# Value products of both images in a row, in every second slot of an attention kernel

## The edit

TensorE's list for all pairs but the last: instead of one P step in each slot, odd slots hold two, those of both images of a head pair, and even slots none. PE_LAST, the list of the last pair, and the lists of the other engines stay. The transfer of `split` to `turned` now waits itself until the value products that read the same slot of `turned` are done, and ScalarE's first write into a slot of `split` waits for the transfer out of it rather than for the value products.

```diff
--- before.py
+++ after.py
@@ -55,18 +55,18 @@
 
 
 PE_ORDER = (
-    each("S", 0, 0) + each("P", 1, 10) + each("Z", 2, 5) + each("V", 0, 0) + each("K", 0, 1)
-    + each("S", 0, 1) + each("P", 1, 11) + each("G", -1, 1) + each("V", 0, 1) + each("G", -1, 2) + each("Y", 1, 0)
-    + each("S", 0, 2) + each("P", 0, 0) + each("K", 0, 2) + each("Y", 1, 1) + each("Z", 1, 0)
-    + each("S", 0, 3) + each("P", 0, 1) + each("Y", 1, 2) + each("Z", 1, 1) + each("V", 0, 2)
-    + each("S", 0, 4) + each("P", 0, 2) + each("Z", 1, 2) + each("K", 0, 3) + each("Q", -1, 0)
-    + each("S", 0, 5) + each("P", 0, 3) + each("V", 0, 3) + each("Q", -1, 1)
-    + each("S", 0, 6) + each("P", 0, 4) + each("K", 0, 4) + each("Q", -1, 2)
-    + each("S", 0, 7) + each("P", 0, 5) + each("V", 0, 4) + each("Q", -1, 3)
-    + each("S", 0, 8) + each("P", 0, 6) + each("G", -2, 0) + each("Q", -1, 4, 5)
-    + each("S", 0, 9) + each("P", 0, 7) + each("K", 0, 5) + each("R", -1, 0) + each("Y", 1, 3) + each("R", -1, 1)
-    + each("S", 0, 10) + each("P", 0, 8) + each("R", -1, 2, 3, 4) + each("V", 0, 5) + each("Y", 1, 4) + each("Z", 1, 3)
-    + each("S", 0, 11) + each("P", 0, 9) + each("K", -1, 0) + each("Y", 1, 5) + each("Z", 1, 4))
+    each("S", 0, 0) + each("Z", 2, 5) + each("V", 0, 0) + each("K", 0, 1)
+    + each("S", 0, 1) + each("P", 1, 10, 11) + each("G", -1, 1) + each("V", 0, 1) + each("G", -1, 2) + each("Y", 1, 0)
+    + each("S", 0, 2) + each("K", 0, 2) + each("Y", 1, 1) + each("Z", 1, 0)
+    + each("S", 0, 3) + each("P", 0, 0, 1) + each("Y", 1, 2) + each("Z", 1, 1) + each("V", 0, 2)
+    + each("S", 0, 4) + each("Z", 1, 2) + each("K", 0, 3) + each("Q", -1, 0)
+    + each("S", 0, 5) + each("P", 0, 2, 3) + each("V", 0, 3) + each("Q", -1, 1)
+    + each("S", 0, 6) + each("K", 0, 4) + each("Q", -1, 2)
+    + each("S", 0, 7) + each("P", 0, 4, 5) + each("V", 0, 4) + each("Q", -1, 3)
+    + each("S", 0, 8) + each("G", -2, 0) + each("Q", -1, 4, 5)
+    + each("S", 0, 9) + each("P", 0, 6, 7) + each("K", 0, 5) + each("R", -1, 0) + each("Y", 1, 3) + each("R", -1, 1)
+    + each("S", 0, 10) + each("R", -1, 2, 3, 4) + each("V", 0, 5) + each("Y", 1, 4) + each("Z", 1, 3)
+    + each("S", 0, 11) + each("P", 0, 8, 9) + each("K", -1, 0) + each("Y", 1, 5) + each("Z", 1, 4))
 
 
 def soft(u):
@@ -691,6 +691,7 @@
                                            v_split[:, k % 2].rearrange("d a b k -> d (a b k)")).then_inc(v_in[k % 2], 16)
                 elif kind == "T":
                     wait(sp, split_made, 12 * p + k + 1)
+                    wait(sp, pv_done, 12 * p + k - 1)
                     sp.sem_inc(sp_go, 1)
                     sp.dma_start_transpose(turned[:, k % 2].rearrange("p a b c d r -> p (a b c d) r"),
                                            split[:, k % 2].rearrange("r a b c d k -> r (a b c d k)")
@@ -891,7 +892,7 @@
                     wait(act, row_inv_made, 12 * p + k + 1)
                     if p == 0 and k == 0:
                         act.wait_ge(split_zeroed, 1)
-                    wait(act, pv_done, 12 * p + k - 1)
+                    wait(act, turned_in[k % 2], 96 * p + 16 * (k // 2))
                     for half in range(2):
                         last = A.activation(split[0:HALF, k % 2, 0, 0, half, :, 0:HALF],
                                             prob[:, 0, half, :].rearrange("p (a k) -> p a k", a=2),
```

## The program it belongs to

```python
qkv = x @ qkv_w.T + qkv_b            # plus low-rank terms on q and v
attn = einsum('bqd,bkd->bqk', q * scale, k) + rel_h + rel_w   # 196 x 196 per image and head
attn = softmax(attn)
out = einsum('bqk,bkd->bqd', attn, v)
y = x_in + out @ proj_w.T + proj_b
```

## Baseline

| | us |
|---|---|
| time, median of 3 (3285.56 to 3288.53) | 3287.11 |
| profiled execution's own time | 3287.48 |
| its span in the trace | 3285.6 |
| TensorE matmuls busy | 3200.6 (97%) |
| VectorE busy | 2749.9 (84%) |
| ScalarE busy | 2125.3 (65%) |
| value products L792 busy (4608 matmuls) | 268.3 |
| packets of the main DMA queue, share of 16 engines | 59.9% |

### Its profile

One profiled execution on the slowest core, in us unless ns is written; L12 is line 12 of the kernel. 1 busy time (PEld: TensorE's weight loads), 2 busy tenths in 40 slices (PEclk: granted clock), 3 DMA queues, 4 the chain that ended last, 5 costly groups with the idle time before them and its releaser, 6 DMA issues.

```text
span 3285.6 us, 78572 instructions
## 1 busy us (share of the span) xinstructions
PE 3200.6 (97%) x31280; PEld 1995.8 (61%) x31280; DVE 2749.9 (84%) x5490; ACT 2125.3 (65%) x5491; POOL 35.2 (1%) x65
## 2 busy tenths in 40 slices
PE   6789999999999999999999999999999999999999
PEld 3456666666666666666666666666666666666665
DVE  8688888888888888888888888888888888888875
ACT  2566666666666666666666666666666666666664
POOL 1000000000000000000000000000000000000000
PEclk6899999999999999999999999999999999999999
DMA  4156776666766666676656776666776666676656
GB/s 148 43 106 127 147 142 122 119 124 131 144 142 124 121 123 131 140 142 127 121 125 128 142 142 130 121 118 133 138 145 131 118 120 133 134 145 137 116 108 126
DMA packets 1265503, 420.09 MB, mean 128 GB/s; under 512 B 1092754, under 2 KB 1245026, under 8 KB 1265138
## 3 DMA queue, kind: packets, MB, share of 16 engines
q1 hardware_dynamic: 1248898, 376.49, 59.9%
q10 hardware_dynamic: 16240, 38.58, 4.0%
HBM read 86.60 MB, written 38.54 MB: 38 GB/s over the span
## 4 chain that ended last, share of the span: by engine, by line
PE 66%; DVE 21%; ACT 7%; issue 2%; DMA 0%; SPq 0%
PE ring L735 35%; PE ring L802 14%; PE score L778 6%; DVE split L995 5%; PE o_ps L792 5%; ACT prob L886 5%; DVE sums L1021 3%; PE ring L757 3%; DVE row_max L973 3%; PE ring L826 2%; DVE split L987 1%; DVE rel_sb L966 1%; DVE k_lo L940 1%; DVE v_split L948 1%; DVE x_sb L1045 1%
## 5 line engine op out<-in xcount | busy, mean ns | idle before, releaser
L735 PE MATMUL ring<-xn,w_hi 128*128 128x392 f16 x6912 | 1712.5, 329 | 4.5 <-PEq L284 4.2
L735 PE MATMUL ring<-xn,w_lo 128*128 128x392 f16 x3456 | 1133.3, 328 | 0.0
L886 ACT ACTIVATE prob<-score,neg_max,exp_scale 98x196 f32<-98x196 f32 x1536 | 769.8, 510 | 306.0 <-DVE neg_max L977 302.8
L735 PEld LDWEIGHTS ring<-xn,w_hi 128*128 128x128 f16 x6912 | 643.0, 96 | 474.1 <-issue 10.0
L995 DVE SCALAR_TENSOR_TENSOR split<-prob,row_inv,split 98x196 f16<-98x196 f32 x1536 | 545.7, 418 | 9.0
L973 DVE TENSOR_REDUCE row_max<-score 98x4 f32<-98x784 f32 x384 | 372.2, 969 | 167.5 <-PE score L778 167.4
L735 PEld LDWEIGHTS ring<-xn,w_lo 128*128 128x128 f16 x3456 | 331.7, 96 | 243.8 <-issue 2.5
L802 PE MATMUL ring<-o_hi,w_hi 128*128 128x392 f16 x1116 | 368.0, 330 | 0.0
L802 PE MATMUL ring<-o_hi,w_lo 128*128 128x392 f16 x1116 | 367.1, 329 | 0.0
L802 PE MATMUL ring<-o_lo,w_hi 128*128 128x392 f16 x1116 | 367.1, 329 | 0.0
L896 ACT ACTIVATE split<-prob,row_inv 98x196 f16<-98x196 f32 x768 | 310.7, 455 | 72.6 <-DVE row_inv L981 71.8
(11 more groups left out here) (152 smaller groups left out, 4531.3 us busy)
## 6 DMA issues: line engine op xcount, KB each, us to landing
x_sb<-in_x ACTq DMA_DIRECT2D x32, 1176.0 KB
y_sb<-in_x SPq DMA_DIRECT2D x186, 196.0 KB
out<-y_sb SPq DMA_DIRECT2D x186, 196.0 KB
rel_q<-rel_sb SPq DMA_DIRECT2D x128, 122.5 KB, 2.3
stage<-in_L_conv_qkv_w SPq DMA_DIRECT2D x3, 2304.0 KB, 19.0
turned<-split SPq DMA_TRANSPOSE x384, 4.2
rel_q<-rel_sb SPq DMA_DIRECT2D x128, 24.5 KB, 2.2
v_tok<-v_split SPq DMA_TRANSPOSE x192, 3.7
```

The source lines that it names most:

```text
L735: last = T.matmul(ring[:, bank, 0:NT], w[:, c, 128 * j:128 * j + 128], xn[:, par, xx, :, c, 0:HALF], start=(c == 0 and part == 0), stop=(c ...
L886: last = A.activation(prob[:, head, half, :], score[0:HALF, head, TOK * half:TOK * half + TOK], ACT.Exp, bias=neg_max[:, k % 2, i:i + 1], ...
```

## A guess before measuring

The prediction took TensorE's sequence to set the pace where the change acts, with VectorE running ahead. Seams saved 19 us (186 x 0.10), less 1 us given back, giving 3269 us, range 3257 to 3285.

## Timing with the edit

The kernel needs nearly the same time, 0.4% less.

| | before | after |
|---|---|---|
| time, median us (lowest to highest, 6 runs each) | 3286.89 (3285.34 to 3288.53) | 3273.93 (3272.01 to 3277.41) |
| ratio of after to before, 95% interval | | 0.996 (0.995 to 0.997) |
| span of the profiled execution, us | 3285.6 | 3275.6 |

The kernel became 13 us faster.

The account below looks back on a forecast made before the run.

Parts of the forecast that it names:

- TensorE sets the pace where the change acts: At the scores: matmuls waited 19.5 us in all, VectorE 167.5 us for scores, so only TensorE's sequence counts.
- A seam costs 0.09 to 0.10 us, and 186 of them give 19 us: TensorE's passages between kinds of block: 0.10 us saved per two slots, six times in each of 31 pairs, 19 us.
- Late transposes, short even slots and longer odd ones together give back 1 us: Delayed transposes, even slots 0.63 us shorter, ScalarE and VectorE waiting half a microsecond longer in odd slots: 1 us lost.
- Transposes of even units start 1 or 2 us later, harmlessly: They wait for the next slot's value products: 1 or 2 us delay, while the products reading them come a slot later.
- The way to the other side, exponentials too late for the next scores: In 186 short slots, scores would wait 0.25 us: 46 us, less 19 saved, giving 3314 us; slower had chance 0.07.

## Looking back

### Why the prediction was right, and where it was off

The forecast was 3269 us (3257 to 3285), from 19 us of saved seams less 1 us given back. The kernel took 3273.9 us against 3286.9: faster, by 13 us. The direction and its reason held, and the time lies well inside the range; the term for what is given back did not hold, and that the sum came within 5 us is partly luck, as errors of up to 13 us in it had opposite signs.

"Shortest" below is the shortest case of a slot in a trace, "waits" is what 30 pairs of images have above it (time at a lower clock included), a seam is the passage of TensorE from one kind of block to another, and a unit is the work of one slot.

The main cause of the measured outcome: with the value products of both images in a row, TensorE makes six passages fewer per pair of images from one kind of block to another, each worth 0.12 us. The shortest slots of a pair add up to 96.68 us instead of 97.25, 17.1 us less in 30 pairs. The value products of even units are also asked for later, which ended waits of 12.9 us in slots 0 and 1. New waits took the larger part of this back, above all 11.4 us more for one sum of VectorE in slot 8, to which TensorE came sooner because the value product in front of it was gone; all in all waits grew by 7.1 us, and the traces differ by 10.0 us. With that sum moved ahead into VectorE's idle time, and nothing else changed, the kernel took 3257.7 us.

**TensorE sets the pace where the change acts.** Only partly. It was read from the scores, which waited 19.5 us in all; that shows who leads at the scores, and not at the steps between them. But from slot 11 to slot 1 and in slots 8 and 9 of the kernel before VectorE sets the pace: with the statistics matmul moved off its 8.0 us wait, that kernel took 3286.1 us, as long as before, since 10.0 us of waits appeared one slot later. With only the last head pair's products put in a row it took 3287.4 us, also unchanged: most of the product's wait in slot 0 was gone (6.3 us to 1.2), but TensorE waited longer for VectorE's diagonal in slot 1 (9.0 us against 6.9) and its transposes waited for ScalarE.

**A seam costs 0.09 to 0.10 us, and 186 of them give 19 us.** Right in kind and a little low. Two single blocks took 1.26 us and the double one 1.14, a saving of 0.12, and the passage that no row of before showed, from scores to full matmuls, is 0.18 us from start to start, like that to value products. When the doubled blocks were taken apart again (with the statistics matmul moved), the shortest slots grew by 0.74 us per pair, 22.2 us in 30 pairs, or 0.12 per seam. The time grew by 11.3 us only (3258.5 to 3269.8), because waits shrank from 21.1 to 9.0 us. Against the kernel before the saving is 0.57 us per pair and not 0.72: the seam of slots 0 and 1 brought nothing, for a reason told next.

**Late transposes, short even slots and longer odd ones together give back 1 us.** This is the step that failed, in both directions. In the two traces, over 30 pairs, slot 8 waits 11.4 us more for VectorE's sum: the product that stood in front of the statistics matmul is gone, and TensorE asks 0.63 us sooner. Slot 7 is 7.4 us longer, nearly all of it in six pairs, where its second product waits for the transpose of unit 5. In the longest case this wait is 1.49 us, and TensorE's granted clock was 0.50 for the 3.4 us behind it, which makes 3.4 us over the shortest. In slot 0 the transposes, now right behind the scores, wait for ScalarE's `yT` (8.9 us at the weight load, in all 31 pairs), so that the shortest slots 0 and 1 together went from 15.95 to 15.98 us instead of 0.12 down. Slot 4 waits 2.1 us more, over half of it in two pairs, for the transposed input `xn`. Against that, 12.9 us of waits in slots 0 and 1 vanish. There, the product had come before its data in some pairs, and VectorE's diagonal was late in the others. The odd slot 11 is 0.5 us longer after the change, which gives VectorE that much more time before slot 1; that this is what ended the second wait is read from the traces and was not tried. It is not the only way to end it: in the kernel with each even product ahead of the odd scores slot 11 is as long as before (7.94 us), and slots 0 and 1 have 1.0 us of waits. What both share is that VectorE's maximum of slot 0 begins 2.7 and 2.6 us after the slot's first score instead of 3.2, so VectorE comes into slot 1 less late. None of these was in the sum, which had looked at the waits of the scores alone.

**Transposes of even units start 1 or 2 us later, harmlessly.** The delay was 2.3 us for unit 4 (issued 8.94 us after the first score of its slot instead of 6.65), and the product that reads unit 4 did not wait in slot 7. But unit 5's transpose, issued 5.4 us behind unit 4's instead of 8.0, then held its queue for 4.05 us (median) instead of 2.60, and its product is the one that waits. That the input load of 1176 KB is part of it shows in the pair without a load, where the transpose took 1.52 us in both kernels, and in the kernel in which the load was issued one slot sooner: 3317.3 us, and in its trace (3303.2 us) 36.3 us of waits in slot 7.

**The way to the other side, exponentials too late for the next scores.** It did not open: scores waited for them 5.6 us, four times in the whole run, against 5.2 us, three times, before.

How the gain splits, as far as it was measured: with the statistics matmul moved in all three, the kernel with single products behind their scores took 3286.1 us, that with the even product moved ahead of the odd scores 3269.8, and that with both in a row 3258.5. So 16.3 us come with the later place of the even products and the two waits that the change moved, and 11.3 with the row. The first share is waits (31.7 us down to 9.0, while the shortest slots grew by 5 us in 30 pairs), the second is seams less new waits.

### What to carry to other kernels

When a block is taken out of an in-order list, look at what now stands next to its predecessor and ask whether that one's data were ready sooner: it will ask for them sooner by the whole length of the block. An engine at 97% busy can still be led by another in some stretches; test this by taking one wait away and looking whether it comes back in the next stretch. A wait for another engine's result is best ended by moving that engine's work into time in which it waits itself, which here left no new wait behind it, while moving the matmul that needs the result did.

### What the runs showed of the hardware that was not expected

A transpose from `split` to `turned` held its queue for 1.5 to 1.7 us in most slots (medians, both kernels). Behind a load of 1176 KB from another queue it took 2.60 us (median of 29 pairs) with the transpose before it 8.0 us ahead, and 4.05 us with that one 5.4 us ahead; in the kernel with the early load the median behind it was 4.62 us and the longest 11.55 us, and the plain transfers behind such a transpose waited.

A short wait of TensorE can cost more than its own length: after the 1.49 us in slot 7 the granted clock was 0.50 for 3.4 us, and in the kernel with the early load it fell six times, each time during or less than 3 us after a wait of 1.2 to 4.4 us for a transpose. Behind another wait there, of 2.54 us, it did not fall.

The mean granted clock of TensorE over the span was 0.986 before and 0.994 after. The first of the 40 slices of the page, with the preparation, has 0.6 before and 0.9 after, but the second pair of images began at 235.1 us in both, so this difference is no part of the gain.
